# Messages from the last pair to the first, with destination rows filled beside them

## The chip, the cores and the metric

The kernel runs on one core of a Trainium2 chip. The metric is the device time of one execution in microseconds (us); the median of three runs of the kernel before is 1533.12 us (1530.29 to 1533.71). The engines are called as in the profile: PE (TensorE, matmul), PEld (its weight load), DVE (VectorE), ACT (ScalarE), POOL (GpSimd), and SP, whose queue here only issues DMAs.

## The reference

100,000 nodes with 64 features, 25,000 edges sorted by destination. A first layer computes attention over the edges of each destination, a second one computes a message per edge, sums it per destination and runs a small network on every node. All of it is f32.

```python
h = relu(layernorm(x))
x = x + tanh(segment_sum(alpha * (h @ W)[src], dst) + bias)        # alpha: softmax over a destination's edges
h = relu(layernorm(x))
m = gelu(concat(h[src], h[dst], edge_attr) @ W_m1 + b_m1)
m = gelu(m @ W_m2 + b_m2)
boxes = segment_sum(m, dst)
c = gelu(concat(h, boxes) @ W_c1 + b_c1)
return x + h + gelu(c @ W_c2 + b_c2)
```

Most nodes receive no edge; for them the attention is only tanh(bias) and boxes is zero.

## The kernel before

Edges lie in 25 pairs of 1000 (two units of four tiles of 125 edges). Edge t of a pair sits in `keep[:, t, 0, :]` (source row) and `keep[:, t, 1, :]` (destination row). As edges are sorted by destination, a segment is a run of neighbouring edges, and every sum over a segment is a scan along the edges, with feature rows on the partitions, that a mask (1 inside a segment, 0 at its border) resets.

**Attention stage**, 28 steps k. POOL gathers both ends of all edges from x (L637, L640), one indirect DMA per tile. In each step DVE normalises one pair's ends, and tables at the head of the file (`ATTEND_AT`, `SEARCH_AT`) say which pairs are attended and searched in it; steps 20, 21, 23 and 24 attend two pairs. `attend(j)` (L1222 to L1230) divides the weighted sums by their denominator, ACT takes tanh (L705), `centre_last` and `finish_last` (L1239 to L1274) form x1 = x + tanh and h1, which is multiplied by `last_f`, so that it is zero except at a segment's last edge; L1274 leaves x1 + h1 in `keep[:, t, 1, :]`. `turn_last` on PE (L1558) transposes h1, ACT copies it out of PSUM (L723) and SP stores it (`store_last`, L497) in `last_dram`. SP works in order: ahead of the next step's `load_decay` (L478), which the running sums L1213 need, stands `store_last`. When a chunk of pairs is complete its softmax weights are made in the same step; steps 5, 10, 15, 19 and 22 to 25 do this, and there DVE ends with L1192, a copy of what PE transposes last (L1587, behind `turn_last`).

**Dense stage**, 21 trips of two tiles of 2000 nodes: DVE adds, centres and normalises (L1354 to L1387), PE and ACT run the node network. Beside it POOL gathers the source rows of layer 2 from `table` (L651, 200 indirect DMAs), and DVE fills h1 of each destination backwards from its last edge over the whole segment: `fill_back` (L1401, 25 scans of 64x1000, one in most trips, two in trips 5, 10, 15 and 20), with its mask and input loaded and its result stored by SP through `fill_dram`.

**Message stage**, 25 pairs q in rising order: DVE normalises the source rows of pair q + 2 (L1436 to L1457), PE turns them, ACT puts them in `ends` beside the filled destination rows; PE and ACT compute messages, `box_sums` on DVE (L1471, two scans of 64x500) sums them forward, so that a segment's last edge holds the total; PE and ACT compute the node network, `turn_back_edges` (L1786) transposes the result and `finish_rows` (L1479) adds x1 + h1. POOL scatters the rows of the pair to `out` (L662, 8 indirect DMAs per pair, rows that are not a last edge have an index out of bounds). The first scatter waits until all dense rows are stored.

The scan L1401 reads its mask `same_b` and its input `last_b`, both in SBUF. L1471 reads its mask in SBUF and the messages in PSUM.

## Time and profile before

| | us |
|---|---|
| median of three runs | 1533.12 |
| the profiled execution | 1533.06 |
| its span in the profile | 1531.2 |
| attention stage, to the first dense instruction | about 725 |
| dense stage | about 458 |
| message stage | about 347 |
| DVE busy | 1175.7 (77%) |
| POOL busy | 1070.9 (70%) |
| PE busy | 997.2 (65%) |

The span is what the profile's clock covers from the first to the last instruction; 1.9 us of the execution lie outside it. A row of a timeline gives the start and the duration in us, the engine, the line, the operation and its operands, and in brackets the idle time before it with what ended that. PEclk is the granted clock of TensorE as a share of 2.4 GHz, so 0.50 is 1.2 GHz all the time.

### The profile page before, as it was taken

The page shows a single profiled execution, that of the slowest core. Times are in us where ns is not written, and L with a number is a line of the kernel's source. Part 1 is how long each engine was busy: PE and PEld are TensorE (multiplying, and loading weights), DVE is VectorE, ACT ScalarE, POOL GpSimd, SP SyncE. Part 2 cuts the span into 40 slices and gives each one's busy share as a digit, 9 for nine tenths or more (in the row PEclk, how much of TensorE's full clock was granted, in tenths as well). Part 3 has the DMA queues.
Part 4 walks back from the last instruction along what each step waited for, and adds up shares of the span by engine and source line. Part 5 has one row for each costly group of instructions (what it writes and reads, how often), then busy time and mean ns, then how long its engine had stood idle before and what let it go on. Part 6 is the DMA issues. An engine that isn't in the chain of part 4 may idle for free.

```text
span 1531.2 us, 14750 instructions
## 1 busy us (share of the span) xinstructions
PE 997.2 (65%) x3848; PEld 567.1 (37%) x3848; DVE 1175.7 (77%) x1855; ACT 797.0 (52%) x1143; POOL 1070.9 (70%) x808
## 2 busy tenths in 40 slices
PE   2766467577567534442578888888887688888800
PEld 2555345355456534342233333333333222222200
DVE  5888789899999889985899999999996456555400
ACT  1544344343444333332566666666666688888600
POOL 7887888888888888502878786877810177777777
PEclk9676555555656555555688787887888799999855
DMA  3333324344344334323666666765653333333211
GB/s 82 91 82 93 79 61 105 70 105 97 88 94 88 75 65 92 64 67 78 126 165 143 154 145 160 182 145 135 168 146 102 81 78 84 86 80 78 52 18 18
DMA packets 141151, 150.07 MB, mean 98 GB/s; under 512 B 104595, under 2 KB 106727, under 8 KB 141070
## 3 DMA queue, kind: packets, MB, share of 16 engines
q1 hardware_dynamic: 102670, 123.36, 32.4%
q0 software_dynamic: 38400, 25.78, 9.5%
q8 instruction: 32, 0.52, 0.1%
q14 instruction: 49, 0.40, 0.1%
HBM read 90.93 MB, written 58.00 MB: 97 GB/s over the span
## 4 chain that ended last, share of the span: by engine, by line
POOL 35%; PE 24%; issue 18%; DVE 12%; ACT 8%; DMA 3%; SPq 1%; DVEq 0%; ACTq 0%
POOL keep L640 14%; POOL keep L637 14%; POOL out_dram L662 7%; PE psum_all L1683 4%; PE psum_all L1713 4%; PE psum_all L1748 3%; PE psum_all L1702 3%; ACT c1t L820 3%; PE psum_all L1768 2%; DVE n_sum L1357 2%; DVE x1n L1354 2%; PE psum_all L1693 2%; DMA decay<-decay_dram 2%; ACT ends L873 2%; DVE h1n L1361 1%
## 5 line engine op out<-in xcount | busy, mean ns | idle before, releaser
L651 POOL DMA_INDIRECT keep<-table,table_i x200 | 318.6, 1593 | 168.5 <-issue 168.5
L662 POOL DMA_INDIRECT out_dram<-keep,last_idx x200 | 240.8, 1204 | 164.2 <-DVE keep L1479 92.8
L640 POOL DMA_INDIRECT keep<-in_x_dram,dst_i x200 | 261.6, 1308 | 61.0 <-issue 61.0
L637 POOL DMA_INDIRECT keep<-in_x_dram,src_i x200 | 248.8, 1244 | 63.4 <-issue 60.7
L1548 PE MATMUL psum_all<-key_diff,side 100*125 100x126 f32 x400 | 122.5, 406 | 44.8 <-ACT side L692 25.9
L1683 PE MATMUL psum_all<-c1t,wc 96*64 96x500 f32 x336 | 138.5, 783 | 3.5 <-ACT c1t L820 3.5
L1524 PE MATMUL psum_all<-ident,wh 125*65 125x125 f32 x200 | 52.7, 417 | 127.0 <-DVE acc L1213 74.6
L820 ACT ACTIVATE c1t<-psum_all,bc 96x500 f32<-96x500 f32 x168 | 105.7, 666 | 42.6 <-PE psum_all L1713 40.8
L1471 DVE TENSOR_TENSOR_SCAN ends<-same,ends,psum_all 64x500 f32<-64x500 f32 x50 | 62.3, 1247 | 85.4 <-ACT psum_all L889 82.8
L1713 PE MATMUL psum_all<-h1t,wc_bh 64*96 64x500 f32 x168 | 95.5, 650 | 49.2 <-ACT c1t L820 49.2
L1548 PEld LDWEIGHTS psum_all<-key_diff,side 100*125 100x125 f32 x400 | 98.4, 303 | 71.9 <-ACT side L692 36.2
L1549 PE MATMUL psum_all<-key_diff,side 101*125 101x126 f32 x400 | 115.7, 388 | 0.0
L1713 PE MATMUL psum_all<-h1t,wc_h 64*96 64x500 f32 x168 | 92.7, 632 | 18.5 <-ACT c1t L820 17.8
L1549 PEld LDWEIGHTS psum_all<-key_diff,side 101*125 101x125 f32 x400 | 99.2, 305 | 0.0
L1533 PE MATMUL psum_all<-w_ext,acc 65*125 65x65 f32 x400 | 87.0, 397 | 8.2 <-DVE acc L1213 8.2
L1533 PEld LDWEIGHTS psum_all<-w_ext,acc 65*125 65x125 f32 x400 | 84.7, 316 | 9.8 <-DVE acc L1213 9.7
L1524 PEld LDWEIGHTS psum_all<-ident,wh 125*65 125x65 f32 x200 | 35.8, 219 | 139.0 <-issue 80.0
L1702 PE MATMUL psum_all<-ident,h1n 125*128 125x125 f32 x336 | 62.6, 348 | 28.8 <-DVE h1n L1378 28.8
L1702 PEld LDWEIGHTS psum_all<-ident,h1n 125*128 125x128 f32 x336 | 50.0, 182 | 76.8 <-issue 42.8
L806 ACT ACTIVATE n_sq<-h1n 125x1024 f32<-125x1024 f32 x42 | 44.2, 1052 | 60.9 <-DVE h1n L1361 60.9
L684 ACT ACTIVATE e_std<-e_var,ln_eps 125x16 f32<-125x16 f32 x25 | 7.7, 308 | 128.3 <-DVE e_var L1045 128.3
L1213 DVE TENSOR_TENSOR_SCAN acc<-decay,acc,psum_all 65x500 f32<-65x500 f32 x50 | 62.2, 1245 | 12.0 <-DMA decay<-decay_dram 5.1
(199 smaller groups left out, 2484.3 us busy)
## 6 DMA issues: line engine op xcount, KB each, us to landing
xn<-in_x_dram SPq DMA_DIRECT2D x42, 480.0 KB
out_dram<-resn SPq DMA_DIRECT2D x42, 480.0 KB
src_b<-src_dram SPq DMA_DIRECT2D x25, 390.6 KB
decay<-decay_dram SPq DMA_DIRECT2D x25, 253.9 KB
last_dram<-last_t SPq DMA_DIRECT2D x50, 125.0 KB, 3.1
last_b<-last_dram SPq DMA_DIRECT2D x25, 250.0 KB, 5.8
same_b<-same_dram SPq DMA_DIRECT2D x25, 250.0 KB, 6.6
fill_dram<-fill SPq DMA_DIRECT2D x25, 250.0 KB, 4.8
```

Source lines behind the costliest of these rows:

```text
L637: pool.indirect_dma_start(out=keep[:, t, 0, :], out_offset=None, in_=x, in_offset=bass.IndirectOffsetOnAxis(ap=src_i[:, t:t + 1], axis=0)) ...
L640: pool.indirect_dma_start(out=keep[:, t, 1, :], out_offset=None, in_=x, in_offset=bass.IndirectOffsetOnAxis(ap=dst_i[:, t:t + 1], axis=0)) ...
L651: pool.indirect_dma_start(out=keep[:, t, 0, :], out_offset=None, in_=table, in_offset=bass.IndirectOffsetOnAxis(ap=table_i[:, t:t + 1], ax ...
L662: pool.indirect_dma_start(out=out, out_offset=bass.IndirectOffsetOnAxis(ap=last_idx[:, t:t + 1], axis=0), in_=keep[:, t, 0, :], in_offset= ...
L820: act.activation(c1t[:, q, :], psum[2 + q % 2][0:HC, 0:4 * P], ACT.Gelu, bias=bc1[:, 0:1]).then_inc(c1_ok, 1)
L1524: last = pe.transpose(psum[0][0:D1, i * P:(i + 1) * P], wh[:, s * TE + i, :], ident[0:P, 0:P])
L1533: last = pe.matmul(psum[1 + s][0:P, i * D1:(i + 1) * D1], acc[s][:, i * P:(i + 1) * P], w0_ext[:, :], start=True, stop=True)
L1548: pe.matmul(to, side[0:RR, 0, e], key_diff[0:RR, 0, :], start=True, stop=False)
L1549: last = pe.matmul(to, side[0:RR + 1, 1, e], key_diff[0:RR + 1, 1, :], start=False, stop=True)
L1683: last = pe.matmul(psum[4 + k][q * D:(q + 1) * D, 0:4 * P], wc2[:, :], c1t[:, 2 * k + q, :], start=True, stop=True)
L1702: last = pe.transpose(psum[c // 4][:, (c % 4) * P:(c % 4 + 1) * P], h1n[s][:, 2 * c:2 * c + 2, :].rearrange("p j d -> p (j d)"), ident[0:P ...
L1713: pe.matmul(psum[2 + q][0:HC, 0:4 * P], wc1_bh[D:2 * D, :] if q else wc1_h[:, :], h1t[q * D:(q + 1) * D, k, :], start=True, stop=True).the ...
```

## The change

Nothing of the mathematics changes. The messages run over the pairs in falling order (`pair(i) = 24 - i`), `box_sums` scans backwards, a segment's total stands at its first edge, and the scatter takes `first_idx` instead of `last_idx`. As the fill also runs backwards, a pair is now filled just before its messages: 24 of the 25 fills move from the dense to the message stage (fill 0 stays in trip 2, `FILL_TRIP`). At the first edge the row to be written also needs tanh of the attention, which only the last edge has, so that is filled too:

- `attend` multiplies the inverse denominator by `last_f` (one small DVE instruction more), so tanh is zero except at last edges; `finish_last` writes tanh + h1 and h1 side by side into `hu_last` and leaves x in `keep[:, t, 1, :]`.
- `turn_last` makes 8 transposes instead of 4, into banks 1 and 2; it waits for the last instruction of `finish_last` and for the next pair's `attend`. ACT makes two copies of 128x500 instead of one, SP one store of 128 rows of 4000 B instead of two stores in pieces of 500 B. `tanh_att(j)` waits for the end of `finish_last(j-1)`.
- A fill scans 128x1000 in place (`filled`, three buffers). SP loads `filled` and `same` with 128 rows each and copies the h1 half to `ends` within SBUF; `fill_dram` and the second mask are gone.
- `turn_back_edges` adds the filled tanh + h1 in PSUM: per tile one matmul of `g3t` and two of `filled` with the identity, in place of one transpose.

```diff
-                dve.wait_ge(den_ok, 2 * j + 2)
+                dve.wait_ge(den_ok, 3 * j + 2)
+                dve.tensor_tensor(den_inv[:, :], den_inv[:, :], last_f[:, t], ALU.mult).then_inc(den_ok, 1)
...
             def turn_last(j):
-                pe.wait_ge(h1_ok, j + 1)
-                if j >= 1:
-                    pe.wait_ge(lastt_ok, j)
-                pe.wait_ge(acc_ok, min(2 * j + 4, 2 * PAIRS))
-                for i in range(TE):
-                    last = pe.transpose(psum[0][:, i * P:(i + 1) * P],
-                                        h1_last[j % 2][:, 2 * i:2 * i + 2, :].rearrange("p t d -> p (t d)"),
-                                        ident[0:P, 0:P])
-                last.then_inc(last_ps, 1)
+                pe.wait_ge(s1_ok, j + 1)
+                pe.wait_ge(att_ok, min(j + 2, PAIRS))
+                for h in range(2):
+                    if j >= 1:
+                        pe.wait_ge(lastt_ok, 2 * j - 1 + h)
+                    for i in range(TE):
+                        last = pe.transpose(psum[1 + h][:, i * P:(i + 1) * P],
+                                            hu_last[:, h * TE + i, :, :].rearrange("p g d -> p (g d)"), ident[0:P, 0:P])
+                    last.then_inc(last_ps, 1)
...
             def tanh_att(j):
...
-                    act.wait_ge(x1_ok, j)
+                    act.wait_ge(s1_ok, j)
...
+            def load_filled(i):
+                if i >= 3:
+                    sp.wait_ge(fin_ps, i - 2)
+                sp.dma_start(filled[i % 3][:, :], last_dram[:, pair(i) * PE_:(pair(i) + 1) * PE_])\
+                    .then_inc(d_filled[i % 3], 16)
+
+            def load_same(i):
+                if i >= 2:
+                    sp.wait_ge(box_ok, 2 * (i - 1))
+                sp.dma_start(same[i % 2][:, :],
+                             same_dram[pair(i) * PE_:(pair(i) + 1) * PE_].partition_broadcast(2 * D))\
+                    .then_inc(d_same[i % 2], 16)
+
+            def copy_filled(i):
+                sp.wait_ge(fill_ok, i + 1)
+                if i >= 3:
+                    sp.wait_ge(ce_ps, 2 * (i - 2))
+                sp.dma_start(ends[i % 3][D:2 * D, :], filled[i % 3][D:2 * D, :]).then_inc(d_ends[i % 3], 16)
...
+            def fill_back(i):
+                dve.wait_ge(d_filled[i % 3], 16 * (i // 3 + 1))
+                dve.wait_ge(d_same[i % 2], 16 * (i // 2 + 1))
...
+                dve.tensor_tensor_scan(filled[i % 3][:, ::-1], same[i % 2][:, ::-1], filled[i % 3][:, ::-1], before,
+                                       ALU.mult, ALU.add).then_inc(fill_ok, 1)
...
                 if q + 2 < PAIRS:
                     centre_gathered(q + 2)
+                if q + 1 < PAIRS:
+                    fill_back(q + 1)
                 box_sums(q)
...
                 for j in range(TE):
-                    last = pe.transpose(psum[7][0:P, j * 2 * D:(j + 1) * 2 * D], g3t[:, j * P:(j + 1) * P], ident[:, :])
+                    pe.matmul(psum[7][0:P, j * 2 * D:(j + 1) * 2 * D], g3t[:, j * P:(j + 1) * P], ident[:, :],
+                              start=True, stop=False)
+                    for h in range(2):
+                        last = pe.matmul(psum[7][0:P, (2 * j + h) * D:(2 * j + h + 1) * D],
+                                         filled[q % 3][0:D, h * UE + j * P:h * UE + (j + 1) * P], ident[0:D, 0:D],
+                                         start=False, stop=h == 1)
                 last.then_inc(fin_ps, 1)
```

Three places in the order of the engines. First DVE in the message stage, one pair, before:

```order
L1436 TENSOR_REDUCE g_sum<-keep 125x8
L1440 SCALAR_TENSOR_TENSOR g_cen<-g_sum,keep 125x512
L1471 SCALAR_TENSOR_TENSOR ends<-same,ends,psum_all 64x500 x2
L1479 TENSOR_TENSOR keep<-psum_all,keep 125x8x64
L1447 TENSOR_REDUCE g_var<-g_sq 125x8
```

and now:

```order
L1439 TENSOR_REDUCE g_sum<-keep 125x8
L1443 SCALAR_TENSOR_TENSOR g_cen<-g_sum,keep 125x512
L1404 SCALAR_TENSOR_TENSOR filled<-same,filled 128x1000
L1477 SCALAR_TENSOR_TENSOR ends<-same,ends,psum_all 64x500 x2
L1485 TENSOR_TENSOR keep<-psum_all,keep 125x8x64
```

The fill of the next pair now stands between the centring and the two scans over the messages. Next PE in the message stage, where a pair's result is turned back, before:

```order
L1768 MATMUL psum_all<-ends,wc_bh 96x500 x2
L1776 MATMUL psum_all<-c1e,wc 64x500 x2
L1786 MATMUL psum_all<-ident,g3t 125x128 x4
```

and now:

```order
L1776 MATMUL psum_all<-ends,wc_bh 96x500 x2
L1784 MATMUL psum_all<-c1e,wc 64x500 x2
L1794 MATMUL psum_all<-ident,g3t 125x128
L1797 MATMUL psum_all<-ident,filled 125x64 x2
L1794 MATMUL psum_all<-ident,g3t 125x128
L1797 MATMUL psum_all<-ident,filled 125x64 x2
```

Four transposes have become twelve matmuls (four times one and two; two of the four are shown). Last PE in the final steps of the attention stage, before:

```order
L1533 MATMUL psum_all<-w_ext,acc 125x65 x8
L1558 MATMUL psum_all<-ident,h_last 128x125 x4
L1587 MATMUL psum_all<-ident,w_row 125x8
L1524 MATMUL psum_all<-ident,wh 65x125 x8
L1533 MATMUL psum_all<-w_ext,acc 125x65 x8
L1558 MATMUL psum_all<-ident,h_last 128x125 x8
```

and now:

```order
L1541 MATMUL psum_all<-w_ext,acc 125x65 x8
L1567 MATMUL psum_all<-ident,hu_last 128x125 x8
L1595 MATMUL psum_all<-ident,w_row 125x8
L1530 MATMUL psum_all<-ident,wh 65x125 x8
L1541 MATMUL psum_all<-w_ext,acc 125x65 x8
L1567 MATMUL psum_all<-ident,hu_last 128x125 x16
```

The transposes of `turn_last` are doubled, and the weights' transpose (L1587 before) stands behind them.

## Rows read from the trace of the kernel before

**Rows 1.** Stretches: us, busy us of each engine (instructions), PEclk, DMA share, GB/s

```profile
540.00:727.00 187.00, 77.47 (x332) 64.44 (x332) 152.34 (x295) 63.03 (x88) 87.39 (x70) 0.50 0.33 71
727.00:1183.00 456.00, 366.85 (x1344) 160.10 (x1344) 409.13 (x339) 298.19 (x440) 309.33 (x193) 0.81 0.61 148
1213.50:1224.70 11.20, 9.29 (x28) 3.22 (x28) 6.04 (x9) 8.91 (x14) 6.86 (x6) 0.85 0.29 73
1224.70:1234.10 9.40, 7.70 (x28) 2.59 (x28) 5.90 (x9) 8.70 (x14) 7.47 (x7) 1.00 0.35 87
```

**Rows 2.** Groups by line: busy us, mean ns, idle before, releasers

```profile
L662 POOL DMA_INDIRECT out_dram<-keep,last_idx x200 | 240.8, 1204 | 164.2 <-DVE keep L1479 92.8 <-issue 71.4
```

**Rows 3.** Timeline of DVE in the attention stage: start, us, operation, [idle before]

```profile
540.60 1.23 DVE L1010 TENSOR_REDUCE psum_all<-keep 125x16 f32<-125x1024 f32 x1 [7.50 <-DMA keep<-in_x_dram,dst_i]
...
636.00 0.17 DVE L1266 TENSOR_TENSOR psum_all<-l_rstd,last_f 125x8 f32<-125x8 f32 x1
636.21 0.69 DVE L1270 SCALAR_TENSOR_TENSOR h_last<-l_cen,psum_all 125x512 f32<-125x512 f32 x1
...
638.39 0.17 DVE L1192 COPY psum_all<-psum_all 125x8 f32<-125x8 f32 x1 [0.57 <-PE psum_all L1587]
```

**Rows 4.** Timeline of PE in the same steps

```profile
636.95 1.09 PE L1558 MATMUL psum_all<-ident,h_last 125*128 125x125 f32 x4 [4.57 <-DVE h_last L1270]
```

**Rows 5.** The chain that ended last, over the end of step 23: start, us, what

```profile
647.45 0.70 DVE att_out L1230
...
648.71 0.58 ACT last_t L723
649.31 0.57 SPq L497
...
650.64 4.28 DMA decay<-decay_dram
```

**Rows 6.** Timeline of DVE in the dense stage, trips with one fill and with two

```profile
906.15 2.28 DVE L1401 TENSOR_TENSOR_SCAN fill<-same_b,fill,last_b 64x1000 f32<-64x1000 f32 x1
...
919.58 1.22 DVE L1369 TENSOR_REDUCE var<-n_sq 125x16 f32<-125x1024 f32 x1 [1.00 <-ACT n_sq L806]
920.72 1.22 DVE L1354 TENSOR_TENSOR x1n<-xn,tanh_b 125x1024 f32<-125x1024 f32 x1
...
941.30 1.22 DVE L1354 TENSOR_TENSOR x1n<-xn,tanh_b 125x1024 f32<-125x1024 f32 x1
...
949.91 2.29 DVE L1401 TENSOR_TENSOR_SCAN fill<-same_b,fill,last_b 64x1000 f32<-64x1000 f32 x1 [0.20 <-DVE fill L1401]
...
963.89 1.22 DVE L1354 TENSOR_TENSOR x1n<-xn,tanh_b 125x1024 f32<-125x1024 f32 x1
...
1047.13 1.22 DVE L1354 TENSOR_TENSOR x1n<-xn,tanh_b 125x1024 f32<-125x1024 f32 x1
```

**Rows 7.** Timeline of ACT in the trip with one fill

```profile
907.42 0.32 ACT L837 ACTIVATE std<-var,ln_eps 125x32 f32<-125x32 f32 x1
```

**Rows 8.** Timeline of POOL beside that fill, and in the message stage

```profile
907.17 2.28 POOL L651 DMA_INDIRECT keep<-table,table_i  x1 [0.31 <-issue]
...
1238.78 1.61 POOL L662 DMA_INDIRECT out_dram<-keep,last_idx  x1 [0.30 <-issue]
```

**Rows 9.** Timeline of DVE in the message stage

```profile
1211.08 2.60 DVE L1471 TENSOR_TENSOR_SCAN ends<-same,ends,psum_all 64x500 f32<-64x500 f32 x2 [4.22 <-ACT psum_all L889]
1214.63 0.69 DVE L1479 TENSOR_TENSOR keep<-psum_all,keep 125x512 f32<-125x512 f32 x1 [0.96 <-PE psum_all L1786]
...
1238.64 0.69 DVE L1440 SCALAR_TENSOR_TENSOR g_cen<-g_sum,keep 125x512 f32<-125x512 f32 x1
```

**Rows 10.** Timeline of PE: matmuls of 65 and of 126 columns, and the turn back

```profile
239.81 1.78 PE L1533 MATMUL psum_all<-w_ext,acc 65*125 65x65 f32 x8
...
1213.58 1.01 PE L1786 MATMUL psum_all<-ident,g3t 128*125 128x128 f32 x4 [1.86 <-ACT ends L873]
```

**Rows 11.** DMA issues: queue, count, KB each, median us from issue to landing

```profile
same<-same_prev_dram SPq DMA_DIRECT2D x25, 250.0 KB, 3.6
```

More of the change, by code:

```diff
@@ L246, in gnn_two_layer_kernel @@
         h1_src = two("h1_src", [P, TP, D])
+        ends = [sb(f"ends{s}", [2 * D, PE_]) for s in range(3)]
+        filled = [sb(f"filled{s}", [2 * D, PE_]) for s in range(3)]
+        same = two("same", [2 * D, PE_])
         scope[0] = dense_phase
-        same_b = two("same_b", [D, PE_])
-        last_b = two("last_b", [D, PE_])
-        fill = two("fill", [D, PE_])
         xn = two("xn", [P, TN, D])
@@ L255, in gnn_two_layer_kernel @@
         scope[0] = ctx
-        ends = [sb(f"ends{s}", [2 * D, PE_]) for s in range(3)]
-        same = two("same", [D, PE_])
         attr = two("attr", [2 * DE, UE])
@@ L416, in gnn_two_layer_kernel, with pair @@
         block = ctx.enter_context(nc.Block())
-        def fills_of(i):
-            return range(PAIRS * i // TRIPS, PAIRS * (i + 1) // TRIPS)
+        def pair(i):
+            return PAIRS - 1 - i
         @block.sync
@@ L648, in _ @@
                 pool.wait_ge(d_x1[s], 32 * ((PAIRS + 1 - s) // 2))
-            for q in range(PAIRS):
-                for t in range(TP * q, TP * (q + 1)):
+            for i in range(PAIRS):
+                for t in range(TP * pair(i), TP * (pair(i) + 1)):
                     pool.indirect_dma_start(
@@ L658, in _ @@
                 pool.wait_ge(d_res[s], 32 * TRIPS)
-            for q in range(PAIRS):
-                pool.wait_ge(res_ok, q + 1)
-                for t in range(TP * q, TP * (q + 1)):
+            for i in range(PAIRS):
+                pool.wait_ge(res_ok, i + 1)
+                for t in range(TP * pair(i), TP * (pair(i) + 1)):
                     pool.indirect_dma_start(
-                        out=out, out_offset=bass.IndirectOffsetOnAxis(ap=last_idx[:, t:t + 1], axis=0),
+                        out=out, out_offset=bass.IndirectOffsetOnAxis(ap=first_idx[:, t:t + 1], axis=0),
                         in_=keep[:, t, 0, :], in_offset=None,
@@ L887, in gelu_message @@
                     act.wait_ge(box_ok, 2 * q)
-                for h in range(2):
+                for h in (1, 0):
                     act.activation(msg[h], psum[0][h * D:(h + 1) * D, 0:UE], ACT.Gelu,
@@ L892, in gelu_hidden_e @@
             def gelu_hidden_e(q):
-                for h in range(2):
-                    act.wait_ge(ce_ps, 2 * q + h + 1)
-                    if h == 0 and q >= 1:
+                for h in (1, 0):
+                    act.wait_ge(ce_ps, 2 * q + 2 - h)
+                    if h == 1 and q >= 1:
                         act.wait_ge(ge_ps, q)
@@ L1462, in box_sums @@
                 dve.wait_ge(d_same[q % 2], 16 * (q // 2 + 1))
-                for h in range(2):
+                for n, h in enumerate((1, 0)):
                     e = slice(h * UE, (h + 1) * UE)
-                    dve.wait_ge(m2_ok, 2 * q + h + 1)
-                    if q + h >= 1:
-                        dve.wait_ge(box_ok, 2 * q + h)
-                    else:
-                        dve.wait_ge(zero_ok, 2)
-                    before = ends[q % 3][0:D, UE - 1:UE] if h else ends[(q - 1) % 3][0:D, PE_ - 1:PE_]
-                    dve.tensor_tensor_scan(ends[q % 3][0:D, e], same[q % 2][:, e], msg[h], before,
-                                           ALU.mult, ALU.add).then_inc(box_ok, 1)
+                    dve.wait_ge(m2_ok, 2 * q + n + 1)
+                    if q + n >= 1:
+                        dve.wait_ge(box_ok, 2 * q + n)
+                    else:
+                        dve.wait_ge(zero_ok, 1)
+                    if h == 0:
+                        before = ends[q % 3][0:D, UE:UE + 1]
+                    else:
+                        before = ends[(q - 1) % 3][0:D, 0:1] if q >= 1 else zero[0:D, 0:1]
+                    dve.tensor_tensor_scan(ends[q % 3][0:D, e][:, ::-1], same[q % 2][0:D, e][:, ::-1],
+                                           msg[h][:, ::-1], before, ALU.mult, ALU.add).then_inc(box_ok, 1)
             def finish_rows(q):
```

165 lines of the change are left out of this document (73 added, 92 removed).

## The prediction

> **What bounds the kernel now.** I read the table of stretches first: the attention stage's end (540 to 727 us) has DVE at 152 of 187 us with TensorE at 1.2 GHz all the time, the dense stage has DVE at 409 of 456 us [rows 1]. That is busy time, so for each stage I looked for the wait that ends last.
>
> Message stage: POOL. Its 200 scatters take 240.8 us and 71.4 us of issue gaps between them, 312.2 us or 12.5 per pair; it waited for DVE 92.8 us ahead of its first scatter [rows 2]. Computing a pair takes 9.4 us where the granted clock is full and 11.2 where it dips, 10.3 on average [rows 1], so results run ahead of the scatters. The stage's length is the time to its first scatter plus 312 us.
>
> Dense stage: not DVE, in spite of its share. A trip with one fill takes 20.58 us (x1n at 920.72 and 941.30), and in it DVE waits 1.00 us for ACT ahead of L1369 [rows 6]. The fill at 906.15 to 908.43 lies nearly beside the root that DVE needs next anyway, which ACT ends at 907.74 [rows 6, 7]. Only a second fill shows in the length: 22.59 us from 941.30 to 963.89.
>
> Attention stage: POOL until step 20, where DVE last waits for gathered rows, 7.50 us [rows 3]. After that nothing waits for POOL any more, and the chain of waits goes round DVE, PE, ACT and SP: attend, the copy of the turned rows at 648.71, its stores at 649.31, and only behind them, at 650.64, the load of the next decay, 4.28 us [rows 5]. What is added after step 20 is added to the time.
>
> **Attention stage, the cost.** Ahead of step 20, the 7.50 us and some 0.7 us per step take up the additions. Behind it:
> The multiply by last_f in attend costs what L1266 costs, 0.17 and its gap, 0.21 us [rows 3], for 11 pairs: 2.3 us.
> In steps 22 to 25 DVE ends with L1192, which already waits 0.57 us for PE [rows 3]. turn_last stands ahead of what it waits for; it now starts one 125x512 instruction later (0.69, as L1270) [rows 3] and makes eight transposes, where four take 1.09 at this clock, about 1.04 more [rows 4]. That is 1.75 us in three steps (in step 25 the next load hides it): 5.2 us.
> After steps 20, 21, 23 and 24 (two pairs) the second pair's turn_last had been done ahead of attend; now it waits for attend. From attend's end (648.15) to the load (650.64) were 2.5 us [rows 5]. Now: 2.05 for eight transposes, 0.58 for the second copy, 0.6 for one store instead of two, gaps 0.25, together 3.5. 1.0 us more, four times: 4.0 us. After step 25 it is 1.1.
> The decay load stands behind a store of 512 KB instead of 250 KB; I add 0.4 us to each of these five loads and to the last store, 2.4 us, between nothing (the pieces grow from 500 to 4000 B) and 1.4 us each (twice a 250 KB landing's part over 2 us of 3.6 [rows 11], an estimate).
> In steps 20 and 21 the middle scan waits 0.6 us for PE behind the longer turn_last: 1.2 us. At the end tanh waits for finish_last (0.9), turn_last for its last instruction (0.7), four more transposes (1.0), one store less (-0.6): 2.0 us.
> Sum 2.3 + 5.2 + 4.0 + 1.1 + 2.4 + 1.2 + 2.0 = 18.2 us. Bounds: 9 if only the first two and half the rest stay visible, 26 if earlier steps spill over the 7.50.
>
> **Dense stage, the gain.** From 941.30 to 1047.13, five trips with six fills, are 105.83 us; five of 20.58 are 102.90. So a second fill costs 2.93 us with the trips after it that settle [rows 6]. Three such groups give 8.8, the last (trip 20) 2.0. In the first trips, where ACT has nothing else to do, I take 4.0 (between 0 and 6: two fills of 2.28 and the settling behind them). Gain 14.8 us. The other 18 fills that go lie beside ACT's table loads and root: their removal gains nothing, as DVE then waits 0.6 us longer for ACT. That the path through ACT and PE is next (also if nothing of the fill is there) is what the 1.00 us wait says.
>
> **Message stage, the cost.** turn_back_edges has eight more matmuls of 64 columns and four that are no transposes any more. Eight records of L1533 are four matmuls of 65 columns and take 1.78 us at 1.2 GHz, 0.445 each [rows 10]: 3.6 us for eight, and I take 0.6 more for the four (1.01 us as transposes [rows 10]). That is 4.2 us at 1.2 GHz, half at full clock. The first pair's turn back at 1213.58 runs slowly, so the first scatter is 4.2 us later; its own fill hides in the 4.22 us that DVE waited for messages [rows 9].
> Does computing stay ahead of the scatters? Full clock: 9.4 + 2.1 = 11.5 us. There is a second loop: box_sums ends (1213.68 in rows 9), finish_rows can only start when the turn back ends, then SP loads filled (twice 250 KB, which land in 3.6 [rows 11]; I take 4.7), the fill takes 2.3, box_sums 2.6 [rows 9]. With fin_ps 0.9 + 2.1 us after box_sums: 3.0 + 4.7 + 2.3 + 2.6 = 12.6 us, and up to 14.7 in a pair at the lower clock. I take 13.2.
> The scatters themselves get longer. A gather of POOL that started at 907.17, during the fill 906.15 to 908.43, took 2.28 us instead of about 1.2 and ended 1.02 after the fill [rows 6, 8]. A scatter that started at 1238.78 during L1440 (two inputs in SBUF, to 1239.33) took 1.61 and ended 1.06 after it [rows 8, 9]; the mean of all is 1.204 [rows 2], as L1471 and L1479 have an input in PSUM. So a POOL issue that begins during a DVE instruction with both inputs in SBUF waits for its end. The fill is such an instruction and is longer than POOL's cycle of 1.5 us, so each one hits an issue: its delay lies between 0.55 and 2.05 us (2.28 + 1.06 less 1.2 and less the 0.1 to 1.6 us by which the issue starts after it), mean 1.3; one seen is 1.07. Fills 3 to 24 run beside scatters: 22 x 1.3 = 28.6 us. Then a pair needs 12.5 + 1.2 = 13.7 us of POOL and stays just above the 13.2 of computing.
>
> The Trainium skill bears on this step (SBUF — State Buffer, Who interferes with whom): it says that a DVE instruction with two SBUF inputs holds the shared pair for its whole length against a GpSimd instruction that reads SBUF; by that rule the trace agrees. The same section infers that generating descriptors needs only the write interface, which such an instruction leaves free; by that inference the 28.6 us would be 0 and the sum 1540.5, and the stretched rows speak against it.
>
> **Sum.** Against the profiled execution's own 1533.06 us (span 1531.2 and 1.9 outside it; the median of the runs is 1533.12): 1533.1 + 18.2 - 14.8 + 4.2 + 28.6 = 1569.3. About 0.2%, 3 us, is what a measurement of this kernel can tell from no change.
>
> **Rivals.**
> A, scatters are not stretched: their read of the index list falls between the fills. For it: the mean of 1.204 us leaves little for 50 such instructions of 0.69 us in this stage [rows 2]. Against it: the fill is longer than POOL's cycle. 1569.3 - 28.6 = 1540.7 us.
> B, computing becomes the bound: with the loop over the load of filled at 14.5 us (low clock in most pairs, loads at 5.5 us), the last pair is ready 24 x 14.5 = 348 us after the first and is scattered in 12 more: 360 instead of 341, 1588 us. It decides from 13.7 us per pair on. For it: PE now waits longer, and the clock dips already.
> C, not slower: the dense stage follows DVE after all, and each of 24 fills taken out gives the 2.0 us by which 22.59 exceeds 20.58 [rows 6], 48 instead of 14.8: 1536 us, within 0.2%. It decides from the point where ACT's part shrinks with DVE's. The wait of 1.00 us ahead of L1369 speaks against it: a trip bound by DVE would have none.
> D, faster: C with A, 1507 us; it needs both.
>
> **How the numbers follow.** Forecast 0.53, B 0.15, A 0.15, C 0.10, D 0.07. The predicted time is 1569. Its own range is 1552 to 1584 (attention 9 to 26, delay of a fill 0.9 to 1.6). To hold 8 in 10 it must take in A and B and leave out C and D: 1537 to 1592. Faster: D and 0.04 of C, 0.11. Within 0.2%: the rest of C and the low edge of A, 0.09. Slower 0.80.
>
> **What would show it.** Right: from the 7.50 us wait to the first dense instruction some 18 us more, with L1192 waiting over 2 us; trips of 20.6 us with DVE waiting more ahead of var; POOL back to back in the message stage with one issue of 1.8 to 3.2 us per pair, and 340 us from first to last scatter. Wrong: trips near 18.5 us (C), scatters all at 1.19 us (A), or POOL waiting for finish_rows in most pairs (B).

## The result, and the profile after

The changed kernel takes 1636.16 us (median of 4 runs, 1634.85 to 1638.54), the kernel before 1532.34 beside it (1530.29 to 1533.71). The ratio is 1.068, with a 95% interval of 1.0664 to 1.0696: slower by 104 us. The forecast of 1569 had the direction right, but the time lies well above its range of 1537 to 1592. The profiled execution's span is 1636.7 us, against 1531.2.

The table of stretches of the kernel after (us, busy us of each engine with instructions, PEclk, DMA share, GB/s), cut where its stages end, and then one pair and three short pieces of its message stage:

```profile
535.20:736.00 200.80, 91.39 (x396) 78.46 (x396) 152.72 (x306) 69.66 (x101) 89.00 (x70) 0.50 0.32 85
736.00:1181.30 445.30, 360.94 (x1344) 153.85 (x1344) 360.72 (x317) 298.13 (x440) 300.26 (x194) 0.82 0.44 115
1181.30:1218.90 37.60, 25.41 (x71) 11.46 (x72) 20.55 (x26) 20.02 (x31) 0.00 (x0) 0.65 0.27 72
1218.90:1633.00 414.10, 359.14 (x1131) 169.36 (x1129) 181.87 (x199) 198.46 (x293) 278.32 (x199) 0.73 0.34 88
...
1329.88:1347.59 17.71, 15.96 (x48) 6.73 (x49) 8.16 (x10) 8.89 (x14) 13.69 (x10) 0.71 0.38 96
...
1347.60:1349.90 2.30, 2.30 (x14) 1.86 (x14) 0.19 (x1) 1.65 (x2) 1.30 (x2) 1.00 0.49 161
1350.30:1356.20 5.90, 5.90 (x14) 2.82 (x13) 2.93 (x6) 1.58 (x2) 2.07 (x2) 0.50 0.37 108
1357.50:1363.50 6.00, 4.33 (x18) 1.39 (x16) 3.66 (x3) 5.47 (x10) 5.09 (x4) 1.00 0.34 75
```

Each stage against the one of before. In the table, "stage" runs between the same instructions of both kernels; the forecast's terms stand beside it.

| stretch | before, us | after, us | change | forecast |
|---|---|---|---|---|
| start to first dense x1n | 725.1 | 736.0 | +10.9 | +18.2 |
| dense stage, to its last addition | 458.5 | 445.3 | -13.2 | -14.8 |
| from there to the first scatter | 32.7 | 37.6 | +4.9 | +4.2 |
| first to last scatter | 311.3 | 414.1 | +102.8 | +28.6 |

Three terms came near in size; the fourth is the whole miss. The groups by line of the message stage answer to [rows 2] (busy us, mean ns, idle before, releasers):

```profile
L663 POOL DMA_INDIRECT out_dram<-keep,first_idx x200 | 279.5, 1398 | 242.9 <-DVE keep L1485 176.0 <-issue 66.9
L1797 PE MATMUL psum_all<-ident,filled 64*125 64x64 f32 x384 | 86.7, 364 | 0.0
L1756 PE MATMUL psum_all<-ends,wm_ends 128*80 128x500 f32 x91 | 81.6, 1051 | 0.0
L1794 PE MATMUL psum_all<-ident,g3t 128*125 128x128 f32 x192 | 59.4, 401 | 40.6 <-ACT ends L875 38.6 <-ACT g3t L906 1.9
L1485 DVE TENSOR_TENSOR keep<-psum_all,keep 125x512 f32<-125x512 f32 x24 | 16.6, 692 | 134.5 <-PE psum_all L1797 134.5
L1404 DVE TENSOR_TENSOR_SCAN filled<-same,filled 128x1000 f32<-128x1000 f32 x22 | 50.5, 2294 | 0.8 <-DMA filled<-last_dram 0.8
```

POOL waits 176.0 us for DVE's finish_rows (L1485). Before, it waited 92.8, nearly all of it ahead of the first scatter. Of the 176.0, 107.1 stand there, and the rest is new and lies between the pairs. DVE in turn waits 134.5 us there for TensorE's last turn-back matmul (L1797). That matmul waits for nothing. So the scatters no longer bound the stage; computing does, and TensorE stands at its end. One pair in the timeline of the kernel after (start, us, engine, line, [idle before]):

```profile
1329.88 0.45 PE L1794 MATMUL psum_all<-ident,g3t 128*125 128x128 f32 x2 [1.76 <-ACT ends L875]
...
1347.59 0.46 PE L1794 MATMUL psum_all<-ident,g3t 128*125 128x128 f32 x2 [1.76 <-ACT ends L875]
1347.98 0.65 PE L1797 MATMUL psum_all<-ident,filled 64*125 64x64 f32 x4
1347.98 0.51 PEld L1797 LDWEIGHTS psum_all<-ident,filled 64*125 64x125 f32 x4
...
1350.98 0.79 PE L1794 MATMUL psum_all<-ident,g3t 128*125 128x128 f32 x2
1351.70 1.10 PE L1797 MATMUL psum_all<-ident,filled 64*125 64x64 f32 x4
1352.72 3.62 PE L1756 MATMUL psum_all<-ends,wm_ends 128*80 128x500 f32 x4
1352.83 0.69 DVE L1485 TENSOR_TENSOR keep<-psum_all,keep 125x512 f32<-125x512 f32 x1 [5.04 <-PE psum_all L1797]
1353.82 1.19 POOL L663 DMA_INDIRECT out_dram<-keep,first_idx  x1 [4.62 <-DVE keep L1485]
1356.65 2.29 DVE L1404 TENSOR_TENSOR_SCAN filled<-same,filled 128x1000 f32<-128x1000 f32 x1
1356.81 3.14 POOL L663 DMA_INDIRECT out_dram<-keep,first_idx  x1 [0.30 <-issue]
1361.18 2.60 DVE L1477 TENSOR_TENSOR_SCAN ends<-same,ends,psum_all 64x500 f32<-64x500 f32 x2 [2.24 <-issue]
1363.58 0.74 PE L1794 MATMUL psum_all<-ident,g3t 128*125 128x128 f32 x2 [1.75 <-ACT ends L875]
```

Pairs start their turn back at 1329.88, 1347.59 and 1363.58: 17.7 and 16.0 us, nearly all of it TensorE's own work (15.96 us of 17.71 in the pair of the table of stretches). Over the stage it is (414.1 - 10.4) / 24 = 16.8 us a pair, where 10.4 is the last pair's seven scatter cycles of 1.49. The turn back runs from 1347.59 to 1352.8, 5.2 us, where it took 1.01 in [rows 10], and the next pair's message layer (L1756) starts right behind it. The same rows show what the forecast feared more: the fill (L1404) waits for nothing, and the box sums (L1477) still wait 2.24 us behind it. The load of filled is not late: the 22 fills wait 0.8 us for it in all.

### The profile page after: what moved, and what is told of

It is laid out like the page before. It is cut to its first block, busy times and chain, and to the rows that moved or that the text cites. A ratio compares the mean times of both kernels' runs of the same rounds, so it can differ in the third digit from the quotient of the medians.

```text
span 1636.7 us, 15927 instructions
## 1 busy us (share of the span) xinstructions
PE 1169.2 (71%) x4450; PEld 678.0 (41%) x4450; DVE 1183.0 (72%) x1880; ACT 811.1 (50%) x1168; POOL 1097.5 (67%) x808
## 4 chain that ended last, share of the span: by engine, by line
PE 40%; DVE 21%; issue 15%; POOL 14%; ACT 8%; DMA 2%; DVEq 0%; SPq 0%; ACTq 0%
POOL keep L641 7%; POOL keep L638 7%; PE psum_all L1691 6%; PE psum_all L1756 5%; PE psum_all L1797 5%; PE psum_all L1721 5%; PE psum_all L1776 4%; PE psum_all L1794 4%; DVE acc L1215 2%; ACT c1t L822 2%; PE psum_all L1710 2%; PE psum_all L1759 2%; ACT ends L875 2%; PE psum_all L1541 2%; DVE h1n L1365 2%
## 5 line engine op out<-in xcount | busy, mean ns | idle before, releaser
L663 POOL DMA_INDIRECT out_dram<-keep,first_idx x200 | 279.5, 1398 | 242.9 <-DVE keep L1485 176.0
L652 POOL DMA_INDIRECT keep<-table,table_i x200 | 308.6, 1543 | 168.4 <-issue 168.4
L638 POOL DMA_INDIRECT keep<-in_x_dram,src_i x200 | 245.1, 1225 | 63.6 <-issue 60.7
L1556 PE MATMUL psum_all<-key_diff,side 100*125 100x126 f32 x400 | 118.6, 395 | 39.7 <-ACT side L693 22.6
L1485 DVE TENSOR_TENSOR keep<-psum_all,keep 125x512 f32<-125x512 f32 x25 | 17.3, 692 | 141.4 <-PE psum_all L1797 141.4
L1477 DVE TENSOR_TENSOR_SCAN ends<-same,ends,psum_all 64x500 f32<-64x500 f32 x49 | 61.1, 1247 | 76.4 <-issue 60.1
L1567 PE MATMUL psum_all<-ident,hu_last 125*128 125x125 f32 x200 | 47.3, 416 | 79.1 <-DVE hu_last L1278 73.2
L1557 PEld LDWEIGHTS psum_all<-key_diff,side 101*125 101x125 f32 x400 | 95.4, 294 | 0.0
L1794 PE MATMUL psum_all<-ident,g3t 128*125 128x128 f32 x200 | 62.6, 405 | 42.3 <-ACT ends L875 40.4
L1756 PE MATMUL psum_all<-ends,wm_ends 128*80 128x500 f32 x100 | 89.5, 1050 | 4.4 <-ACT ends L875 4.4
L1797 PE MATMUL psum_all<-ident,filled 64*125 64x64 f32 x400 | 91.1, 367 | 0.0
```

Of the source, the lines that this page charges most:

```text
L638: pool.indirect_dma_start(out=keep[:, t, 0, :], out_offset=None, in_=x, in_offset=bass.IndirectOffsetOnAxis(ap=src_i[:, t:t + 1], axis=0)) ...
L652: pool.indirect_dma_start(out=keep[:, t, 0, :], out_offset=None, in_=table, in_offset=bass.IndirectOffsetOnAxis(ap=table_i[:, t:t + 1], ax ...
L663: pool.indirect_dma_start(out=out, out_offset=bass.IndirectOffsetOnAxis(ap=first_idx[:, t:t + 1], axis=0), in_=keep[:, t, 0, :], in_offset ...
L1556: pe.matmul(to, side[0:RR, 0, e], key_diff[0:RR, 0, :], start=True, stop=False)
L1557: last = pe.matmul(to, side[0:RR + 1, 1, e], key_diff[0:RR + 1, 1, :], start=False, stop=True)
L1756: pe.matmul(psum[1 + h][0:HM, 0:UE], wm1_ends[:, :], ends[q % 3][:, h * UE:(h + 1) * UE], start=True, stop=False)
```

## The experiments

Two theories. Theory 1: TensorE's twelve-matmul turn back lies in the chain that computes a pair, so it is its length that binds. Theory 2: the loop through the load, the fill and the copy binds (the forecast's rival B), or the scatters that the fill stretches.

**The turn back without the residual.** In turn_back_edges:

```diff
-                    pe.matmul(psum[7][..j..], g3t[:, j * P:(j + 1) * P], ident[:, :], start=True, stop=False)
-                    for h in range(2):
-                        last = pe.matmul(psum[7][..j, h..], filled[q % 3][0:D, ..], ident[0:D, 0:D],
-                                         start=False, stop=h == 1)
+                    last = pe.transpose(psum[7][..j..], g3t[:, j * P:(j + 1) * P], ident[:, :])
```

> The changed kernel with its turn back cut to the four transposes of g3t; the eight matmuls on `filled` are left out, so tanh + h1 is missing from the rows it scatters. Loads, scans and copies of `filled` all stay. Theory 1 (TensorE's turn back stands in the chain that computes a pair and its twelve matmuls make that chain longer than the eight scatters): a pair loses 3.3 us at full clock and up to 6.0 us at half clock of its 16.6 us, so computing falls to 10.6 to 13.3 us and the scatters bind again at 8 x 1.49 + 1.95 = 13.9 us; first to last scatter start goes from 414 to about 25 x 13.9 = 347 us, the time to about 1569 us. Theory 2 (the loop load of `filled`, scan, copy into `ends`, message layer binds): nothing of that loop is touched, 1630 to 1637 us.

Measured: 1560.44 us, ratio to before 1.0184 (1.0164 to 1.0204). First to last scatter went from 414.1 to 345.5 us (expected 347); the time was expected at about 1569, and the first scatter also came 9 us earlier (1209.9 for 1218.9). The groups by line of this kernel's message stage:

```profile
L663 POOL DMA_INDIRECT out_dram<-keep,first_idx x200 | 271.3, 1356 | 170.6 <-DVE keep L1485 95.4 <-issue 75.1
L1485 DVE TENSOR_TENSOR keep<-psum_all,keep 125x512 f32<-125x512 f32 x24 | 16.4, 682 | 11.6 <-PE psum_all L1794 11.4
```

POOL's wait for finish_rows is back at the 95.4 us of the start, DVE's for the turn back at 11.6. Eight matmuls and four that are transposes again are worth 75.7 us, 68.6 of them between first and last scatter. Every load, fill and copy of Theory 2's loop was still there. Its fills wait 41.5 us in all for the load of filled, so that loop stands not far behind, but POOL doesn't wait for it.

**The fills cut short.** In fill_back, all but the first scan over 4 columns in place of 1000:

```diff
-                dve.tensor_tensor_scan(filled[i % 3][:, ::-1], same[i % 2][:, ::-1], filled[i % 3][:, ::-1], before, ..)
+                n = PE_ if i == 0 else 4
+                dve.tensor_tensor_scan(filled[i % 3][:, 0:n][:, ::-1], same[i % 2][:, 0:n][:, ::-1],
+                                       filled[i % 3][:, 0:n][:, ::-1], before, ..)
```

> The changed kernel with every backward fill but the first cut from 1000 to 4 columns, so the filled rows are wrong from the second pair on; everything else stands. Theory 1 (TensorE's chain binds): the scan lies in a wait of VectorE's, so a pair keeps its 16.6 us or loses some tenths, while the scatters of 3.14 us beside a scan go back to 1.19; 1620 to 1637 us. Theory 2 (the fill's loop binds, or its stretch of the scatters): a pair loses 2.2 us (the scan) or the scatters' 1.95 us, 24 times: 1583 to 1590 us.

Measured: 1637.3 us, ratio 1.0683 (1.0661 to 1.0705), the changed kernel's own time; first to last scatter 414.1, the same to a tenth. The stretch of the scatters did vanish, as this kernel's group shows by its mean of 1189 ns:

```profile
L663 POOL DMA_INDIRECT out_dram<-keep,first_idx x200 | 237.8, 1189 | 284.6 <-DVE keep L1486 220.2 <-issue 64.5
```

41.7 us of POOL time went and all of it came back as waiting for finish_rows. So neither the fill nor the stretched scatter lies on the path of the changed kernel. The loads of filled stay in this run; that they do not bind either is shown by the 0.8 us above. Theory 2 falls in both forms.

**Only the matmuls, in the kernel before.** Its turn_back_edges gets the twelve matmuls, the eight on `ends[q % 3][0:D, ..]`; nothing else changes:

```diff
-                    last = pe.transpose(psum[7][..j..], g3t[:, j * P:(j + 1) * P], ident[:, :])
+                    pe.matmul(psum[7][..j..], g3t[:, j * P:(j + 1) * P], ident[:, :], start=True, stop=False)
+                    for h in range(2):
+                        last = pe.matmul(psum[7][..j, h..], ends[q % 3][0:D, ..], ident[0:D, 0:D],
+                                         start=False, stop=h == 1)
```

> The kernel before, with the turn back written as in the changed kernel: four matmuls on g3t and eight matmuls of 64 rows, on the box sums in `ends` in place of a filled residual (so the box sums are added to the rows scattered, which is wrong). No fill, load or copy is added to its message stage. Theory 1: the twelve matmuls alone make computing 16 us or so, over the 12 us of the scatters; the message stage grows by 24 x 4 = 90 us or so, to 1610 to 1630 us. Theory 2 (the matmuls are hidden beneath the scatters, as the prediction had it): 1532 to 1545 us.

Measured: 1641.66 us, ratio 1.0717 (1.0697 to 1.0737). The kernel before, with this edit alone, is as slow as the whole change, and slower than the 1610 to 1630 us expected. First to last scatter is 416.0 us. Its groups by line:

```profile
L662 POOL DMA_INDIRECT out_dram<-keep,last_idx x200 | 237.8, 1189 | 276.6 <-DVE keep L1479 208.6 <-issue 68.0
L1479 DVE TENSOR_TENSOR keep<-psum_all,keep 125x512 f32<-125x512 f32 x24 | 16.6, 692 | 152.6 <-PE psum_all L1789 152.6
```

**Four plain matmuls.** As the first experiment, but with pe.matmul(.., start=True, stop=True) on g3t in place of pe.transpose.

> The changed kernel with the turn back cut to four plain matmuls on g3t (no transposes, no matmuls on `filled`; tanh + h1 is missing from the rows). It splits the price of the turn back: a transpose of g3t took 0.17 us at full clock, one written as a matmul 0.41 to 0.46 by the changed kernel's trace, so 1 to 1.2 us a pair at full clock and 2 to 2.4 at half, against 0.6 in the prediction. Computing stays beneath the scatters: 1560 to 1572 us.

Measured: 1559.93 us in one run, as with transposes. The timeline of TensorE in this kernel gives the price of one turn back at full clock and at half:

```profile
1344.07 1.11 PE L1794 MATMUL psum_all<-ident,g3t 128*125 128x128 f32 x8 [1.66 <-ACT ends L875]
...
1357.09 2.04 PE L1794 MATMUL psum_all<-ident,g3t 128*125 128x128 f32 x8 [1.76 <-ACT ends L875]
```

and the same in the kernel with transposes, at full clock:

```profile
1357.58 0.68 PE L1794 MATMUL psum_all<-ident,g3t 128*125 128x128 f32 x4 [1.76 <-ACT ends L875]
```

So a plain f32 matmul of 128 columns leaves two records and takes 0.28 us, a transpose one record and 0.17. The four cost 0.43 us more at full clock, under the 1 to 1.2 expected; in the changed kernel, each followed by two matmuls on filled, they take longer, as the prices in the next section show.

**The same matmuls, at another place.** The whole change, with the turn back moved behind the next message layer:

```diff
                 messages_hidden(q)
+                if q >= 2:
+                    turn_back_edges(q - 2)
                 if q >= 1:
                     node_hidden(q - 1)
...
-                if q >= 1:
-                    turn_back_edges(q - 1)
```

DVE's finish_rows(q - 2) goes ahead of the fill, and a fourth buffer of filled takes the place of h1t.

> The changed kernel, whole, with the turn back of pair q-2 behind the first message layer of pair q, where TensorE waits for the Gelu, and not ahead of it; a fourth buffer of `filled` and the last addition one pair later go with that. The same matmuls run. Theory 1a (it is the place of the turn back in the chain that costs): the chain loses the turn back and gives back at most what doesn't fit into TensorE's wait of 1.9 to 2.5 us, so the scatters bind at 13.9 us, about 1570 us. Theory 1b (TensorE is short of time as such, 11.5 us a pair at full clock and up to 20 at half): the time stays over 1600 us. Theory 2 (loop through the loads of `filled`): the load gains a pair's time, and the result would also be near 1570 us, but then the run with four transposes alone would not be faster than the changed kernel.

Measured: 1598.13 us, ratio 1.0429 (1.0409 to 1.0449), just under Theory 1b's bound of 1600 and far from 1a's 1570. Its stretch from first to last scatter, then two pairs that follow each other:

```profile
1219.50:1593.30 373.80, 314.80 (x1121) 145.23 (x1120) 180.48 (x195) 197.11 (x289) 273.93 (x200) 0.81 0.37 96
...
1305.91:1319.01 13.10, 11.08 (x50) 5.33 (x48) 7.09 (x8) 8.68 (x13) 9.33 (x8) 1.00 0.37 89
1319.01:1336.63 17.62, 15.95 (x51) 6.95 (x49) 9.43 (x11) 9.13 (x14) 14.42 (x11) 0.71 0.44 125
```

and TensorE's one wait in such a pair, from its timeline:

```profile
1316.21 1.88 PE L1758 MATMUL psum_all<-ends,wm_ends 128*80 128x500 f32 x4 [2.02 <-ACT ends L876]
```

The same matmuls cost 40.3 us less of that stretch at the new place, and 62.5 us of the 102.8 remain: 15.1 us a pair is still over what the scatters need. The expectation had TensorE wait for the Gelu there, and the trace shows no such wait: in both kernels TensorE waits once in a pair for the turned source rows (ACT's copy into `ends`), and it idles 373.8 - 314.8 = 59.0 us of the stretch here, 414.1 - 359.1 = 55.0 in the changed kernel. So the move filled no wait. What fell is the busy time, by 44.3 us for the same matmuls, at a clock of 0.81 for 0.73.

The pairs here come by turns, eleven at full clock, like the 13.10 us one, and eleven at 0.71, like the 17.62 us one, which is as long as the changed kernel's pair at 0.71 (17.71). Theory 1a falls: it is TensorE's own time that binds (1b), and whether it stays under the 13.9 us of the scatters is decided by the granted clock. Why the full clock comes more often in this order is open.

**The residual on VectorE.** The whole change, with SyncE copying the tanh + h1 half of filled to a 128x500 tile:

```diff
+            def add_residual(q):
+                dve.wait_ge(d_u[q % 2], 32 * (q // 2 + 1))
+                dve.wait_ge(ge_ok, q + 1)
+                dve.tensor_tensor(g3t[:, :], g3t[:, :], u_t[q % 2][:, :], ALU.add).then_inc(add_ok, 1)
```

and four transposes behind add_ok in turn_back_edges. The tile lies in the buffer `h1t`, the name that the profile shows.

> The changed kernel, whole, with the residual added by VectorE and not by TensorE: SyncE copies the tanh + h1 half of `filled` into a 128x500 tile (two issues a pair), VectorE adds it to g3t (about 0.66 us) behind the box sums, and the turn back is four transposes again. Theory 1 (TensorE's twelve matmuls were the whole cost): computing is 10 to 12 us a pair, the scatters with one stretched issue bind, first to last scatter 345 to 352 us, 1560 to 1568 us. Rival (any work added behind the Gelu of g3t costs as much as TensorE's did, or the two added issues delay the message layer's inputs): a pair of 14 us or more, 1575 to 1600 us.

Measured: 1569.8 us, ratio 1.0233 (1.0217 to 1.025), just above the 1560 to 1568 of Theory 1. First to last scatter 349.7 us, within it. The groups by line show that the load of filled, which was not late in the changed kernel, is next: the fill waits 3.8 us a pair for it.

```profile
L675 POOL DMA_INDIRECT out_dram<-keep,first_idx x200 | 268.1, 1340 | 185.0 <-DVE keep L1502 115.0 <-issue 70.0
L1416 DVE TENSOR_TENSOR_SCAN filled<-same,filled 128x1000 f32<-128x1000 f32 x22 | 50.6, 2302 | 82.7 <-DMA filled<-last_dram 82.7
L1495 DVE TENSOR_TENSOR g3t<-g3t,h1t 128x500 f32<-128x500 f32 x24 | 15.5, 646 | 3.6 <-ACT g3t L918 3.6
```

It is the changed kernel done better by 66 us, and still slower than before.

**The price of the fill beside the scatters.** The first experiment's turn back together with the fills cut to 4 columns:

> The run with four transposes and without the residual, and in addition every backward fill but the first cut to 4 columns. With computing out of the way it gives the price of the fill beside the scatters. If the scans stretch the scatters (30 scatters over 1.4 us, 33.8 us in all, in the run before it): first to last scatter falls from 345.5 to about 312 us, the time from 1560.4 to about 1527 us. If the stretch is hidden by something else: no more than 5 us less.

Measured: 1529.86 us, ratio 0.9979 (0.9969 to 0.9989), where 1527 was expected. First to last scatter 316.0 us, the mean of a scatter back at 1.20:

```profile
L663 POOL DMA_INDIRECT out_dram<-keep,first_idx x200 | 240.2, 1201 | 178.4 <-DVE keep L1486 101.7 <-issue 76.7
```

Once computing is out of the way, the fills cost 345.5 - 316.0 = 29.5 us.

**Two terms of the attention stage.** First, on TensorE, the calls swapped:

```diff
-                if js and js[0] >= 1:
-                    turn_last(js[0] - 1)
                 if c is not None:
                     weights_by_edge(c)
+                if js and js[0] >= 1:
+                    turn_last(js[0] - 1)
```

> The changed kernel with two calls swapped on TensorE in the attention stage: the transpose of a chunk's softmax weights goes ahead of the eight transposes of the previous pair's last rows. The prediction charged the wait behind those eight at 5.2 us in all for three steps. If that term is real: VectorE's copy of the weights waits some tenths in place of 2.13 us in steps 22 to 25, the first dense x1n starts 5 to 8 us earlier than 736.0, the time is 1628 to 1632 us. If the wait only moves to the next one behind it (the sums of the step, the decay): within 2 us of 1636.

Measured: 1635.68 us, ratio 1.0676 (1.0657 to 1.0694): no difference from the changed kernel. And, on VectorE, the added multiply taken out of attend:

```diff
-                dve.tensor_tensor(den_inv[:, :], den_inv[:, :], last_f[:, t], ALU.mult).then_inc(den_ok, 1)
-                dve.wait_ge(den_ok, 3 * j + 3)
```

> The changed kernel without the added multiply of 1/denominator by last_f, so every edge's attention output is stored and filled (wrong from there on). The prediction charged it at 2.3 us of the attention stage. If that is right: first dense x1n at 733 to 734.5, 1633 to 1635 us. If VectorE's waits hide it: 736, 1636 us.

Measured: 1641.16 us, ratio 1.0716 (1.0701 to 1.0731): if anything slower than the change, with an instruction less, and outside both expectations. Timelines of DVE at the start of step 20, first of the changed kernel, then with the calls swapped, then without the multiply:

```profile
535.09 0.20 DVE L1194 COPY psum_all<-psum_all 125x32 f32<-125x32 f32 x1 [2.17 <-PE psum_all L1595]
535.19 1.22 DVE L1012 TENSOR_REDUCE psum_all<-keep 125x16 f32<-125x1024 f32 x1
```

```profile
538.52 1.23 DVE L1012 TENSOR_REDUCE psum_all<-keep 125x16 f32<-125x1024 f32 x1 [8.10 <-DMA keep<-in_x_dram,dst_i]
```

```profile
542.66 1.23 DVE L1012 TENSOR_REDUCE psum_all<-keep 125x16 f32<-125x1024 f32 x1 [6.36 <-DMA keep<-in_x_dram,dst_i]
```

From this row to the first x1n it is 200.8 us in the changed kernel, 196.5 with the swap (735.03 - 538.52) and 196.3 without the multiply (738.97 - 542.66). Behind step 20 both edits gained, 4.3 and 4.5 us. In the swapped kernel the waits of L1194, 8.6 us in four steps, are gone, and those for the decay's scan (L1215) are 4.1 us longer. Ahead of step 20 both edits lost, 3.3 and 7.5 us, where DVE waits for gathered rows: L1012's waits for them are 30.6 us in all in the changed kernel, and 41.2 and 41.8 in these two. These are single profiles, but seven kernels with an unchanged attention stage (the changed one and six of its edits) start this row at 534.9 to 535.8 and take 200.8 to 203.0 us from there, so both shifts are clear of what varies by itself.

**A version that beats both.** In the kernel before, a second fill in a trip is what shows [rows 6]; four of its 21 trips held two. Here the first trip has two, the others one, and three go where DVE waited 6.0 and 3.6 us at the end of the stage:

```diff
-            return range(PAIRS * i // TRIPS, PAIRS * (i + 1) // TRIPS)
+            return range(i + (i > 0), i + 2)
...
             add_nodes(TRIPS - 1, 1)
+            fill_back(TRIPS + 1)
+            fill_back(TRIPS + 2)
             finish_nodes(TRIPS - 1, 0)
+            fill_back(TRIPS + 3)
             finish_nodes(TRIPS - 1, 1)
```

with SyncE's stores in the same order.

> The kernel before, whole, with its 25 fills laid one to a dense trip (two in the first, where VectorE waits for ScalarE) and three in the drain, where VectorE waits 6.0 and 3.6 us for TensorE; before, four of the 21 trips held two. If what a fill costs in the dense stage is the second one in a trip: 3 or 4 x 2.3 us less and up to 2 us back from the last fill's later store, 1522 to 1526 us. If it is each fill alike: no gain, 1529 to 1534 us.

Measured: 1526.76 us against 1533.57, ratio 0.9954 (0.9941 to 0.9968), a gain of 0.5% and 0.8 us short of the range expected. The dense stage fell from 458.5 to 450.4 us. Its last fills, in the timeline of DVE:

```profile
1164.04 2.29 DVE L1405 TENSOR_TENSOR_SCAN fill<-same_b,fill,last_b 64x1000 f32<-64x1000 f32 x1
1170.78 2.29 DVE L1405 TENSOR_TENSOR_SCAN fill<-same_b,fill,last_b 64x1000 f32<-64x1000 f32 x1 [4.45 <-DMA same_b<-same_dram]
...
1174.11 2.28 DVE L1405 TENSOR_TENSOR_SCAN fill<-same_b,fill,last_b 64x1000 f32<-64x1000 f32 x1
```

With the swap of weights_by_edge and turn_last on top:

> The kernel before, whole, with its fills spread one to a trip as in the run of 1526.8 us, and with the softmax weights' transpose ahead of the turn of the last rows on TensorE. In the kernel before that turn is four transposes and the copy behind it waits about 0.58 us in four steps: 1 to 2.5 us less than with the spread fills alone, 1524 to 1526 us against 1533.6; if the wait only moves on: 1526.8.

Measured: 1521.89 us against 1532.07, ratio 0.9935 (0.9922 to 0.9949), the fastest kernel of this study, and below the 1524 us expected. Its first x1n stands at 722.3 (725.1 before, 727.1 with the spread fills alone). The two intervals overlap at the edge, and the swap did nothing for the changed kernel, so how much of what lies between them (4.9 us by the medians, 3.4 when each is set against its own kernel before) is the swap's stays open.

## Why the prediction was right and wrong

**Wrong: "Does computing stay ahead of the scatters?"** This is the step that failed. The forecast put computing at 11.5 us a pair at full clock, the loop through the load at 12.6 to 14.7, and took 13.2, just under the scatters' 13.7. The measured pair is 16.8 us, and POOL waits for finish_rows between pairs, the sign that the forecast had named for rival B. The mechanism of rival B, computing as the bound, is what happened, with a chance of 0.15 and 14.5 us as its price, and for another reason: the loop through the load never bound in the changed kernel (cutting the fills changed nothing), the turn back did (adding it alone to the kernel before gave 416.0 us, taking it out gave 345.5). Two terms of that step were too small:

The price of the turn back was too small. At full clock a tile's g3t matmul and its two on filled take 0.41 and 0.57 us (from one start to the next), 3.96 for four tiles (1305.91 to 1309.87 in the kernel with the turn back moved) against 0.68 as transposes: 3.3 us more, where the forecast had 2.1. At half clock a tile takes 1.74 (1350.98 to 1352.72). The record of 65 columns that the forecast scaled from [rows 10] stands in a run of eight alike; here matmuls of 128 and of 64 rows take turns, and the g3t one takes 0.41 us among them, 0.28 in a run of its own kind. Why turns cost more is not shown. Over the stage, busy time of L1794 and L1797 is (59.4 + 86.7) / 24 = 6.1 us a pair.

The clock was the other half. The forecast added the turn back to times of [rows 1], where one pair ran at 1.00 and one at 0.85, and so kept the clock of before. But TensorE, with more to do in each pair and the same one wait of 1.76 us, was granted 1.2 GHz far more often: 0.73 over the stage, and 0.50 in the whole stretch from 1350.3 to 1356.2, in which it was busy without a pause, as it had been from 1347.59 on. L1756 takes 3.62 us there and L1797 goes from 0.65 to 1.10. So what was there became slower too. At full clock the chain would be 9.4 + 3.3 = 12.7 us, an estimate from these rows, under the scatters' 13.9, and the stage would have been near 345 us. In the changed kernel no pair ran at full clock: they take 16.0 to 17.7 us at 0.71 to 0.79. The kernel with the turn back moved has such pairs: with the same matmuls, 13.1 us at full clock and 17.6 at 0.71. So the price alone would have left computing just beneath the scatters, and the clock took it over.

One sign was there to be read: the scatters had 13.7 us and the forecast put computing at 13.2. With a margin of 0.5 us and a clock that already dipped, computing as the bound deserved more than a chance of 0.15.

**Right, and hidden: the stretched scatters, 28.6 us.** A scatter issued during a fill takes 3.14 us and ends 1.01 us after the scan (1359.95 against 1358.94), as the gather and the scatter of [rows 8] did. In the changed kernel, where POOL stands waiting when results come, each of 22 is hit in the same way. With four transposes, where POOL runs back to back, the fills cost 29.5 us, 1.34 each where the forecast had a mean of 1.3. Rival A, no stretch, falls. In the changed kernel itself the term was worth nothing, since POOL waited anyway. The Trainium skill says (SBUF — State Buffer, Who interferes with whom) that a VectorE instruction with two SBUF inputs contends with a GpSimd instruction that reads SBUF; by that rule these runs agree. The inference in the same section, that generating descriptors needs only the write interface, did not spare these scatters: 33.8 us of stretch with the fills in full, 2.9 with them cut. A scatter also reads its index list from SBUF, and no run tells which of the two is held up. (The forecast's 1540.5 for the sum without the stretch should read 1540.7, as in its rival A.)

**Right: the dense stage, -14.8.** It gave -13.2, its trips take 20.5 us (x1n at 906.90 and 927.40) where those with one fill took 20.58, and DVE is not its bound: with the fills gone, DVE's reciprocal waits for ACT's root 29.7 us in all. Rival C, 48 us, falls. The gain could be had without the rest of the change: spreading the doubled fills brought 8.1 us of it.

**Near by luck: the first scatter, +4.2,** was +4.9. From the first turn back to finish_rows it is 7.06 us (1210.16 to 1217.22) where it was 1.05, so this term was 6.0 at a low clock; what stands ahead of it was 1.1 us shorter.

**Half right: the attention stage, +18.2.** Behind step 20 the stage is 200.8 us long where it was 725.1 - 540.6 = 184.5, +16.3, and the wait of L1194 is over 2 us as foretold. Without that wait the stretch behind step 20 was 4.3 us shorter (forecast 5.2), without the multiply 4.5 (forecast 2.3); both stretches also began later, and how much of the gain comes of that is not shown. The step that missed is "ahead of step 20, the 7.50 us take up the additions": that start is no fixed point. It came 5.4 us earlier, and moved by up to 7.5 us between kernels that differ in one small instruction. The gathers had landed earlier; why is open. POOL's gathers are longer than 1.21 us each by 24.5 us in all in the changed kernel, by 26.7 in the one before, by 30.1 without the multiply, so where they meet DVE's instructions may have a part in it; but with the swap, at 23.0, the start was late all the same.

**The sum.** The version with the residual on VectorE gives 1569.8, the forecast's 1569.3 nearly. That is chance in good part. Its first x1n stands at 737.4, 12.3 us later than before where 18.2 were forecast, and first to last scatter is 38.4 us longer where 28.6 were forecast, with fills that wait for their load; these misses largely cancel. What it does show is that the turn back on TensorE was the error that moved the time out of the range.

## What to carry to other kernels

Where a change puts work on an engine in a serial chain, price the chain and not the engine's share, at both levels of the granted clock, and charge the lower one to what was there before as well. Two bounds half a microsecond apart are one case in two, not a forecast with a rival. An addition of a second operand through TensorE's accumulation is not free: here twelve f32 matmuls in place of four transposes cost 69 to 105 us of the stage, and one VectorE instruction of 0.65 us and two copies did the same work for 4 us of it (349.7 against 345.5), 9 of the whole time.

## What the hardware showed that I had not expected

An f32 transpose of 128x125 on TensorE takes 0.17 us at full clock and leaves one record, the same as a plain matmul 0.28 and two (0.68 and 1.11 us for four). A matmul on `filled`, with half the rows and half the columns moved, takes 0.28 as well. Its weights still have 125 columns, and loading those for a tile's two takes 0.51 of their 0.57 us (the PEld row at 1347.98).

The granted clock fell with the work added: 0.91 from 1230 to 1400 us in the kernel before, where TensorE was busy 139.3 of 170 us, 0.73 in the same stretch of the changed one, busy 152.5. With the turn back moved it was 0.82 at 150.0 busy, so busy time alone does not tell it. And it fell to half not after an idle stretch but while TensorE was busy: 1.00 from 1347.6 to 1349.9, 0.50 from 1350.3 on, with no wait between.

With one VectorE instruction less (0.17 us, 25 times) the kernel was no faster, and the wait for gathered rows at step 20 ended 7.5 us later.
